# The last key unit's low half behind the bias row, one bank for the row sums, and a value step moved, in a Perceiver-style block

### What does this kernel compute?

```python
x  = layer_norm(ctx)                       # 4 x 4096 x 256
lat = layer_norm(latents)                  # 4 x 256 x 256
q  = lat @ Wq                              # 16 heads of 64
k, v = split(concat([x, lat]) @ Wkv, 2)    # 4352 keys
attn = softmax(q @ k.T * 64 ** -0.5)
out  = (attn @ v) @ Wout                   # added to the latents
```

### What was edited?

In each pair, one value step leaves the gap behind key unit 8 (`VALUES` has seven entries that are used; the last of these goes from 2 to 1). Before the last guess stand the steps 10 and 11 now instead of 11 and 12; the steps 12 and 13 stand behind it, ahead of the first score part, where none stood; step 14 comes ahead of the other score part, step 15 behind the row sums, and step 16 alone behind the scores' second halves. VectorE makes the low half of the last key unit behind `tops` instead of ahead of the last `max_step`. The four row sums lie in one bank of psK, and ScalarE copies all 512 columns in one instruction; VectorE copies none. Work in multiplications stays the same.

```diff
-VALUES = (2, 1, 2, 1, 2, 1, 2, 3)
+VALUES = (2, 1, 2, 1, 2, 1, 1)
 # ScalarE
-                    for s in range(v, EARLY_V - 2):
+                    for s in range(v, EARLY_V - 1):
                         value_step(s)
                     act.wait_ge(row_sum, p + 1)
-                    nc.scalar.copy(QB[64:65, 0, :], psK[0:1, 0, 0:NLAT]).then_inc(row_ready2, 1)
-                    value_step(EARLY_V - 2)
+                    nc.scalar.copy(QB[64:65, :, :], psK[0:1, 1, :].rearrange("p (h n) -> p h n", h=2)).then_inc(row_ready, 1)
+                    value_step(EARLY_V - 1)
                     for s in range(NS):
                         prob_step(s, s % 2)
-                        if 1 <= s <= 2:
-                            value_step(EARLY_V - 2 + s)
+                        if s == 1:
+                            value_step(EARLY_V)
 # VectorE
                     for u in range(UNITS):
-                        if 0 < u and u in DVE_UNITS:
-                            key_step(p, u)
                         max_step(u)
 ...
-                    dve.wait_ge(row_sum, p + 1)
-                    nc.vector.tensor_copy(QB[64:65, 1, :], psK[0:1, 1, 0:NLAT]).then_inc(row_ready, 1)
+                    key_step(p, UNITS - 1)
 # TensorE
-                        if s >= EARLY_V - 1:
+                        if s >= EARLY_V:
                             pe.wait_ge(v_lo, at + s + AHEAD)
 ...
-                    for s in range(v, EARLY_V - 3):
+                    for s in range(v, EARLY_V - 4):
                         value_step(s)
                     guess_step(UNITS - 1)
+                    for s in range(EARLY_V - 4, EARLY_V - 2):
+                        value_step(s)
 ...
                     score_part(1, 1, 0)
-                    value_step(EARLY_V - 3)
+                    value_step(EARLY_V - 2)
                     pe.wait_ge(guess_read, halves_through(p, UNITS - 1))
                     score_part(0, 0, 0)
                     pe.wait_ge(top_ready, p + 1)
-                    wait_unit_read(pe, p, UNITS - 1)
                     wait_unit_read(pe, p, UNITS - 2)
 ...
-                            last = nc.tensor.matmul(psK[0:1, h, i * P:(i + 1) * P], tops[:, u:u + 1], turner[:, :],
-                                                    start=True, stop=True)
+                            last = nc.tensor.matmul(psK[0:1, 1, (h * 2 + i) * P:(h * 2 + i + 1) * P], tops[:, u:u + 1],
+                                                    turner[:, :], start=True, stop=True)
                     last.then_inc(row_sum, 1)
-                    value_step(EARLY_V - 2)
+                    value_step(EARLY_V - 1)
                     pe.wait_ge(row_ready, p + 1)
-                    pe.wait_ge(row_ready2, p + 1)
                     for s in range(2):
                         score_part(s, s, 1).then_inc(scores, 1)
-                    value_step(EARLY_V - 1)
                     value_step(EARLY_V)
-                    pe.wait_ge(v_lo, at + EARLY_V - 2 + AHEAD)
+                    wait_unit_read(pe, p, UNITS - 1)
+                    pe.wait_ge(v_lo, at + EARLY_V - 1 + AHEAD)
                     high_step(0, 0)
```

More of the change, by code:

```diff
@@ L204, in cross_attention @@
         row_ready = sem("row_ready")
-        row_ready2 = sem("row_ready2")
         scores = sem("scores")
```

### What did one profiled run look like?

How to read it: one execution, slowest core, us unless ns; L and a number is a source line. 1 busy time by engine, 2 the same in 40 slices (tenths; PEclk the granted TensorE clock), 3 DMA queues, 4 the chain that set the end, 5 groups by cost and what they waited for, 6 DMA issues and landing times. The chain is left out here.

```text
span 595.1 us, 16446 instructions; the slowest of 8 cores (591.5 to 595.1 us)
## 1 busy us (share of the span) xinstructions
PE 548.6 (92%) x6614; PEld 426.3 (72%) x6614; DVE 479.8 (81%) x714; ACT 396.5 (67%) x813; POOL 197.4 (33%) x238
## 2 busy tenths in 40 slices
PE   0479999999999999999999999999999989898897
PEld 0345689569856985797589768966896689665796
DVE  6998878787977888798779887988797859767775
ACT  0686676668766866685678567856775678566664
POOL 6103730462056106510750174037304720132123
PEclk9979999999999999999999999999999999998999
DMA  7933631362145215511550264035203665170000
GB/s 185 258 43 86 140 96 29 88 142 66 29 113 126 58 33 121 123 49 42 133 140 10 60 141 121 20 75 132 48 2 82 146 166 169 30 236 2 2 2 10
DMA packets 48491, 52.87 MB, mean 89 GB/s; under 512 B 7584, under 2 KB 35616, under 8 KB 47904
## 3 DMA queue, kind: packets, MB, share of 16 engines
q1 hardware_dynamic: 48416, 51.83, 35.8%
HBM read 23.36 MB, written 0.13 MB: 39 GB/s over the span
## 5 line engine op out<-in xcount | busy, mean ns | idle before, releaser
L675 DVE TENSOR_TENSOR PL<-PR 128x1024 f16<-128x1024 f32 x136 | 166.0, 1226 | 41.7 <-ACT PR L505 40.6
L662 DVE TENSOR_REDUCE maxes<-psS 128x2 f32<-128x1024 f32 x128 | 150.8, 1220 | 31.6 <-PE psS L827 31.6
L505 ACT ACTIVATE PR<-psS 128x1024 f32<-128x1024 f32 x136 | 138.6, 1026 | 39.8 <-PE psS L839 39.8
L388 POOL TENSOR_TENSOR K_lo<-Kf,K_hi 128x512 f16<-128x512 f32 x56 | 64.7, 1156 | 230.8 <-ACT Kf L471 208.5
L395 POOL TENSOR_TENSOR VP<-Vf,VP 128x256 f16<-128x256 f32 x136 | 98.5, 724 | 59.8 <-ACT VP L498 46.0
L742 PE MATMUL psV<-Wqkv_hi,W_mid 128*128 128x128 f16 x1088 | 95.8, 219 | 0.0
L839 PE MATMUL psS<-QA,KS 128*128 128x256 f16 x544 | 81.8, 273 | 5.3 <-DVE maxes L662 4.5
L850 PE MATMUL psK<-VP,PR 128*128 128x129 f16 x1088 | 84.6, 220 | 1.7 <-ACT PR L505 1.7
L742 PEld LDWEIGHTS psV<-Wqkv_hi,W_mid 128*128 128x128 f16 x1088 | 74.6, 98 | 14.9 <-issue 2.1
L839 PE MATMUL psS<-QB,KU 65*128 65x256 f16 x544 | 80.6, 272 | 0.0
L850 PEld LDWEIGHTS psK<-VP,PR 128*128 128x128 bf16 x1088 | 72.2, 98 | 4.8 <-ACT PR L505 2.0
(11 more groups left out here) (273 smaller groups left out, 746.6 us busy)
## 6 DMA issues: line engine op xcount, KB each, us to landing
KS<-K_hi SPq DMA_DIRECT2D x64, 128.0 KB, 2.3
KS<-K_lo SPq DMA_DIRECT2D x64, 128.0 KB, 2.4
KU<-K_hi SPq DMA_DIRECT2D x64, 128.0 KB, 2.4
W_early<-in_experts SPq DMA_DIRECT2D x6, 768.0 KB, 6.4
W_mid<-in_experts SPq DMA_DIRECT2D x6, 768.0 KB, 11.4
W_early<-in_ctx SPq DMA_DIRECT2D x4, 1024.0 KB, 11.2
W_late<-in_experts SPq DMA_DIRECT2D x5, 768.0 KB, 11.5
Wqkv_raw<-in_L_xattn_Wkv SPq DMA_DIRECT2D x16, 128.0 KB, 3.5
```

What stands on the lines that cost most here:

```text
L388: nc.gpsimd.tensor_tensor(K_lo[:, slot, cols], Kf[:, u % 2, 0:unit_width(u)], K_hi[:, slot, cols], ALU.subtract).then_inc(k_lo2, 1)
L505: nc.scalar.activation(PR[:, buf, :], psS[:, buf, :], ACT.Exp, scale=S_SCALE).then_inc(probs, 1)
L662: nc.vector.tensor_reduce(maxes[:, u, 2 * i:2 * i + 2], guesses[:, 2 * i:2 * i + 2, :], AX.X, ALU.max).then_inc(guess_read, 1)
L675: nc.vector.tensor_tensor(PL[:, buf, :], PR[:, buf, :], hi, ALU.subtract).then_inc(rest, 1)
```

### How long did it take before?

| | before |
|---|---|
| median of 3 runs (range) | 601.72 us (600.79 to 602.8) |
| the profiled execution, its own time | 596.87 us |
| its span, first to last instruction, slowest core | 595.1 us |
| PE busy | 548.6 us, 92% |
| DVE busy | 479.8 us, 81% |
| ACT busy | 396.5 us, 67% |
| GpSimd (POOL) busy | 197.4 us, 33% |

### Did it help?

The edit cost 0.55% of the run time.

The changed kernel takes 605.09 us (median of 9 runs, 603.28 to 607.58), the kernel before beside it 601.72 us (median of 9, 600.79 to 604.59): ratio 1.0055, 95% interval 1.003 to 1.008. It is slower by 3.4 us; no change had been forecast, and the median lies just above the range. Ratios are formed from the executions in the fast state alone, not from the medians shown, and can differ from the quotient of these by 0.002.

The account below looks back on a forecast made before the run. TensorE was taken to bound cross attention; -0.8 us for waits removed, +0.65 for the guess, +0.2 for the row copy gave +0.05 us a pair, 0.4 us over 8 pairs: 602.1 us, range 599.2 to 604.8.

Parts of the forecast that it names:

- the one on the low half: End of each pair's projection: postponing the last key unit's low half gains VectorE 0.4 us.
- the guess of unit 7 wait for VectorE's reading of unit 6: TensorE, one value step fewer before the guess: a new wait of about 0.65 us a pair.
- the wait of 0.56 us for the maxima of unit 7: TensorE's first score part, end of projection: moved value steps cover this wait, 4.5 us over 8 pairs.
- Two short gaps around the bias row: TensorE, each pair: 0.25 us together; with the 0.56 us wait, about 0.8 us a pair to be had.
- VectorE's top values come earlier: VectorE's chain from unit 6 to `tops`: gains 0.3 us at the guess and 0.4 us by the postponed low half.
- the row sums then wait for TensorE and start later: Row sums in each pair: they wait for TensorE rather than `tops`, starting some 0.2 us later.
- the single copy of 512 columns: Behind the row sums: replaces two parallel copies of 256, takes 0.6 us, TensorE waits about 0.2 us for the row.
- the exponential starts 0.4 us later: First exponential of each pair, on ScalarE: begins 0.4 us later than its former 192.83.
- the slack ahead of the first value products: The exponential's first half ended 0.5 us ahead of these products; the later start uses that up.
- The sum of these: Per pair: -0.8 + 0.65 + 0.2 = +0.05 us, 0.4 us over 8 pairs, no change that counts.
- The strongest way to the slower side: Row copy held up behind ScalarE's value step 14: 604.5 us; chance of slower by over 0.3%: 0.29.

### Why was the prediction wrong?

The main cause: in the last pair of heads the postponed low half of the last key unit holds up a weight load that stands behind its copies in the same transfer queue, and ScalarE, TensorE and TensorE's clock pay for it one after the other. With the load put ahead of the copies, everything else changed, the time falls from 599.67 to 595.06 us (ratio to before 0.9984 instead of 1.0056); with the low half made early in the last pair alone, and the order in the queue left as it is in the changed kernel, it is 596.5 us (1.0013). The kernel before takes 595.5 us beside each of them.

The path in the trace: the load of the weights of expert 6 leaves at 481.4 to 482.0 us instead of 480.0 (480.6 with the low half early in the last pair: 0.6 us are not the copies' doing, as the last value step, which the load waits for as well, ends that much later); it lands 7.5 us after its issue in the mean of the cores instead of 6.2, for a reason that stays open; ScalarE, in whose program the conversion of these weights stands between two exponentials, stands up to 4.0 us there; TensorE waits up to 3.3 us; and on the five cores where it waits 2.2 us and more its granted clock is then 0.50, the 1.2 GHz level, for 3.4 us. These are figures of the chip on which the two kernels took 595.5 and 599.67 us. In the first comparison, at 601.72 and 605.09 us, one profile of each kernel is all there is; there TensorE stands 0.6 to 3.1 us at this place on six of eight cores of the changed kernel, and 0.5 to 1.7 us on four of the kernel before.

The step that failed is the one on the low half. The prediction counted the postponed low half of the last key unit as a gain of 0.4 us on VectorE's chain to the top values, put everything else that it does at nothing, and stopped there: it followed who waits for the top values, but not who waits for the low half. Its readers are the transfers of the last unit, and behind them in the queue stand other transfers. In seven pairs no engine is held up by that; in the eighth what stands there is wanted some 5 us after its issue.

The rest, point by point.

- That one value step fewer behind the projection of unit 8 makes the guess of unit 7 wait for VectorE's reading of unit 6 was right; said 0.65 us, measured 0.47 us, eight times.
- That the wait of 0.56 us for the maxima of unit 7 disappears was right: there is none. Two short gaps around the bias row, put at 0.25 us together, were to go as well; the one ahead of the row sums stays at 0.21 us.
- That VectorE's top values come earlier, by 0.3 + 0.4 us, was right: 6.12 us behind the first maximum of unit 6 instead of 6.77.
- That the row sums then wait for TensorE and start later was right in kind: said 0.2 us, measured 0.4 us (191.70 - 184.21 = 7.49 against 191.09 - 184.01 = 7.08).
- That the single copy of 512 columns takes 0.6 us was right (0.57), but that it makes TensorE wait 0.2 us was wrong: the scores' second half starts 1.05 us behind the row sums (192.75 - 191.70), before 1.00 (192.09 - 191.09). The value step between them hides the copy but for 0.05 us.
- That the exponential starts 0.4 us later was right: 9.23 us behind the maximum of unit 6 instead of 8.82. That the slack ahead of the first value products just suffices was not: TensorE's weight load stands 0.3 us there in each of the eight pairs, where on the same core it did not before. The profile doesn't name what releases it; the first half of the exponential ends 0.2 us ahead of the products.
- The sum of these, +0.05 us a pair, was of the right size, 0.1 us measured, 0.8 us in all, but partly by luck: a copy that costs less than said and a wait that was put at nothing stand against each other. Alone the 0.8 us would have been within 0.3%, as forecast.
- The strongest way to the slower side, a row copy held up behind a value step of ScalarE (604.5 us), came near in time by chance; the copy takes its turn at once, and what holds up ScalarE is a weight conversion some 8 us later, in one pair.

With the value steps moved and nothing else changed, the ratio is 0.9999 and seven pairs take 400.25 us from top values to top values, 399.4 before and 400.3 in the whole change. With the low half, the bank and the copy changed and the value steps as before, they take 397.9 us, 0.2 us a pair less, and the ratio is still 1.0034. So there was a saving to be had, the moved value steps undo it, and the queue takes back more than it; the loss comes with the low half and not with the value steps.

The stretches of granted clock 0.81 that four cores showed in the first profile of the changed kernel tempt to another story. When both kernels ran again on another chip neither had any, and the ratio was 1.0056, against 1.0055 the first time.

On the lower level of the clock, the Trainium skill's page "TensorE: Matmul & The Clock Gate" (Part 1: The HAM clock gate) says that TensorE's clock is throttled by default and that activity releases the throttle. The trace agrees: on those five cores 0.50 follows the wait, and 1.00 comes back with the products running.

### What carries over to other kernels?

When an instruction is postponed, follow all readers of what it writes, the transfers too, and then what stands behind those in the same queue; the last round of a loop is where something else stands there. Averages over eight pairs hide a loss that falls in one: look for waits that come once and are long, and compare the cores among themselves. Where an engine has side work between steps of the main chain, as ScalarE has here, the main chain waits for the side work's inputs too.

### What did the runs show of the hardware?

- A wait of TensorE can cost one and a half times itself: on one core of the changed kernel 3.3 us of standing were followed by 3.4 us at a granted clock of 0.50, and in 3.2 us of these 27 products started instead of 56. Waits of 0.4 to 1.8 us at the same place had no such stretch behind them in any run; of waits between 1.9 and 2.5 us some had (2.00, 2.06), some hadn't (1.97, 2.45).
- The first load of 768 KB landed 4.5 to 5.0 us after its issue on one core of each pair (1, 2, 4, 6) and 7.5 to 8.0 us on the other (0, 3, 5, 7) in the second profile of the kernel before; in the first it was 4.9 to 5.6 on cores 1, 3, 4, 6 and 6.7 to 7.9 on the others. With six short copies between it and the five loads that follow, it landed in 5.0 to 6.3 us on all eight. The Trainium skill's page "HBM Reference" (Specifications (TRN2)) says that the two cores of a domain share its bandwidth; that the landings part within the pairs fits, but no run here had one core alone.
- With the value steps moved and the rest as before, VectorE's tiny `tops` instruction took 0.43 to 0.44 us instead of 0.17; on core 4 the last of them ended at 477.10, with a GpSimd subtraction that had begun 0.24 us before it and ended at 477.08. The Trainium skill's page "SBUF — State Buffer" (SBUF: two separate sides) describes a port pair of VectorE and GpSimd that one of them holds for a whole instruction; the two ends agree with that, and it was not tried further.
